# Turning projected queries in 32x32 blocks on VectorE and regrouping them by DMA, in place of TensorE turns

## The edit

The columns of the query weights are reordered on the host, so that a bank holds, within each quarter of 128 columns, 32 dimensions of each of the four heads. VectorE turns the bank in 32x32 blocks into `q_b`. SyncE writes `q_b` to a scratch in DRAM, waits, and reads it back in four transfers that put the blocks into place in `q_t`, now with the head as the innermost index. The two ScalarE copies and the four TensorE turns are gone; the squares wait for VectorE and read their head as four runs of 32 columns. The order of the weight loads on SyncE is interleaved with these transfers.

```diff
-        q_n = sb("q_n", [P, 2, R, P])
-        q_t = sb("q_t", [P, 2, R, P])
+        q_b = sb("q_b", [P, 2, R * P])
+        q_t = sb("q_t", [P, 2, P, R])
...
+            def turn_blocks(t):
+
+                n = t % 2
+                sp.wait_ge(s.q_blocked, t + 1)
+                after(sp, s.q_in_dma[n], 16 * NB * (t // 2))
+                sp.dma_start(q_dram[n], q_b[:, n, :]).then_inc(s.q_out_dma[n], 16)
+                sp.wait_ge(s.q_out_dma[n], 16 * (t // 2 + 1))
+                after(sp, s.s_done, t - 1)
+                blocks = q_dram[n].rearrange("(i c) (j f) -> j c i f", i=NB, j=NB)
+                for j in range(NB):
+                    sp.dma_start(q_t[NR * j:NR * j + NR, n].rearrange("p (i r) h -> p i (r h)", i=NB),
+                                 blocks[j]).then_inc(s.q_in_dma[n], 16)
...
+            load_wq(0)
+            load_wq(1)
+            load_wo(0)
+            load_wo(1)
+            for m in range(2, 6):
+                load_wq(m)
+            turn_blocks(0)
+            load_wo(2)
+            turn_blocks(1)
+            load_wo(3)
+            for i in range(NT):
+                g, j = i // B, i % B
+                last = g == G - 1
+                if i + 2 < NT:
+                    turn_blocks(i + 2)
+                if j == 0 and g:
+                    load_wo(4 * g + 3)
+                if j == 1 and not last:
+                    load_wq(4 * g + 6)
+                if j == 2 and not last:
+                    load_wo(4 * g + 4)
+                if j == 3 and not last:
+                    load_wq(4 * g + 7)
+                if j == 4 and not last:
+                    load_wo(4 * g + 5)
+                if j == 5 and not last:
+                    load_wo(4 * g + 6)
+                if j == 6 and g < G - 2:
+                    load_wq(4 * g + 8)
+                if j == 7 and g < G - 2:
+                    load_wq(4 * g + 9)
+                if last and j == 2:
+                    sp.wait_ge(s.wq_lo_done, 4 * G)
+                    sp.wait_ge(s.wo_lo_done, 4 * G)
+                    load_ff(0, 4)
...
-            def copy_q(t):
-                act.wait_ge(s.q_done, t + 1)
-                after(act, s.q_turned, t - 1)
-                copy(q_n[:, t % 2], pb[Q_BANKS[t % 2]][:]).then_inc(s.q_copied, 1)
-
             def square_q(t):
 
-                act.wait_ge(s.q_done, t + 1)
+                act.wait_ge(s.q_blocked, t + 1)
                 after(act, s.q_mean, t - 1)
                 after(act, s.q_squared, t)
                 if t == 0:
                     act.wait_ge(s.k_squared, 2 * B)
                 if t == LAST:
                     act.wait_ge(s.row_sums, 1)
+                heads = lambda a: a.rearrange("p (j h c) -> p h j c", j=NB, h=R)
                 for h in range(R):
-                    ins = act.activation(junk[:, bass.ts(h, P)], pb[Q_BANKS[t % 2]][:, bass.ts(h, P)], ACT.Square,
+                    ins = act.activation(heads(junk[:])[:, h], heads(pb[Q_BANKS[t % 2]][:])[:, h], ACT.Square,
                                          accum_out=q_ss[:, t % 2, h:h + 1])
                 ins.then_inc(s.q_squared, 1)
-
-            def save_q(t):
-                act.wait_ge(s.q_turned, t + 1)
-                after(act, s.s_done, t - 1)
-                copy(q_t[:, t % 2], pb[5][:]).then_inc(s.q_saved, 1)
...
-            copy_q(0)
             square_q(0)
-            save_q(0)
             save_values(B - 1)
-            copy_q(1)
             square_q(1)
...
                 exps(i)
                 if i >= 1:
                     save_p(i - 1)
-                if i + 1 < NT:
-                    save_q(i + 1)
                 if i + 2 < NT:
-                    copy_q(i + 2)
                     square_q(i + 2)
                 if i >= NT - 4:
                     if i == NT - 4:
...
+            def block_q(t):
+
+                dve.wait_ge(s.q_done, t + 1)
+                after(dve, s.q_out_dma[t % 2], 16 * (t // 2))
+                dve.transpose(out=q_b[:, t % 2, :].rearrange("p (j r h) -> p j h r", j=NB, h=R),
+                              in_=pb[Q_BANKS[t % 2]][:].rearrange("p (j h c) -> p j h c", j=NB, h=R)).then_inc(s.q_blocked, 1)
+
+            block_q(0)
             mean_q(0)
+            block_q(1)
...
                 scores(i)
                 if b >= 1:
                     ln_apply(2 + b, b - 1)
+                if i + 2 < NT:
+                    block_q(i + 2)
                 normalise(i)
...
-            def turn_q(t):
-                pe.wait_ge(s.q_copied, t + 1)
-                after(pe, s.q_saved, t)
-                for h in range(R):
-                    ins = pe.transpose(pb[5][:, bass.ts(h, P)], q_n[:, t % 2, h, :], ident[:])
-                ins.then_inc(s.q_turned, 1)
-
             def scores(t):
                 g, b = t // B, t % B
-                pe.wait_ge(s.q_saved, t + 1)
+                pe.wait_ge(s.q_in_dma[t % 2], 16 * NB * (t // 2 + 1))
                 after(pe, s.s_masked, t)
                 for h in range(R):
-                    ins = pe.matmul(pb[0][:, bass.ts(h, P)], q_t[:, t % 2, h, :], k_t[:, g, bass.ts(b, P)],
+                    ins = pe.matmul(pb[0][:, bass.ts(h, P)], q_t[:, t % 2, :, h], k_t[:, g, bass.ts(b, P)],
                                     start=True, stop=True)
...
             queries(0)
             values(B - 1, 0)
-            turn_q(0)
             values(B - 1, 1)
             queries(1)
...
-                if i + 1 < NT:
-                    turn_q(i + 1)
                 if i >= 2:
                     project_out(i - 2)
...
-        "wq_t": a["L0_xattn_q_proj_w"].reshape(G, R * P, KT, P).transpose(0, 2, 3, 1).reshape(G * KT, P, R * P),
+        "wq_t": a["L0_xattn_q_proj_w"].reshape(G, R, NB, NR, KT, P).transpose(0, 4, 5, 2, 1, 3).reshape(G * KT, P, R * P),
```

More of the change, by code:

```diff
@@ L42 @@
 RING = 6
+NR = 32
+NB = P // NR
 SELF_SCALE = float(P) ** -0.5
@@ L102, in __init__ @@
         self.q_done = sem("q_done")
-        self.q_copied = sem("q_copied")
+        self.q_blocked = sem("q_blocked")
         self.q_squared = sem("q_squared")
@@ L106, in __init__ @@
         self.q_rsqrt = sem("q_rsqrt")
-        self.q_turned = sem("q_turned")
-        self.q_saved = sem("q_saved")
         self.s_done = sem("s_done")
@@ L152, in __init__ @@
         self.x_dma = [sem(f"x_dma{i}") for i in range(2)]
+        self.q_out_dma = [sem(f"q_out_dma{i}") for i in range(2)]
+        self.q_in_dma = [sem(f"q_in_dma{i}") for i in range(2)]
 def after(eng, sem, value):
@@ L161, in build @@
 def build(nc, x_nat, x_cols, x_rows, ctx_t, mask, wq_t, wkv_t, wo_t, qn_w, kn_w,
-          gate_wt, gate_last, gate_bias, w1, b1_t, w2, b2, out):
+          gate_wt, gate_last, gate_bias, w1, b1_t, w2, b2, out, q_dram):
     with ExitStack() as stack:
@@ L304, in build @@
         hid = sb("hid", [P, 2, HALF_T])
-        cur[0] = at["q_n"]
+        cur[0] = at["q_b"]
         gate_b = sb("gate_b", [P, E, D])
@@ L423, in load_ff @@
                     sp.dma_start(raw[:, n % 4, :], (w1, w2)[w][e, k * P:(k + 1) * P, :]).then_inc(s.ff_dma[n % 4], 16)
-            load_ff(0, 4)
+            load_wq(0)
[33 more added lines that the diff above has]
+                    load_ff(0, 4)
             sp.wait_ge(s.s_done, NT)
@@ L1463 @@
     out = nc.dram_tensor("out", (B, P, D), F32, kind="ExternalOutput").ap()
-    build(nc, *aps, out)
+    q_dram = nc.dram_tensor("q_dram", (2, P, R * P), F32).ap()
+    build(nc, *aps, out, q_dram)
     r = run(nc, [arrays], core_ids=[0])
```

## What the kernel has to compute

```python
def _L0_xattn_ref(hidden_states, cross_attention_states, attention_mask, ...):
    n_rep = NUM_HEADS // NUM_KV_HEADS                      # 32 // 8 = 4
    q = (hidden_states @ q_proj_w.T).reshape(B, Q, 32, 128).transpose(0, 2, 1, 3)
    k = (cross_attention_states @ k_proj_w.T).reshape(B, KV, 8, 128).transpose(0, 2, 1, 3)
    v = (cross_attention_states @ v_proj_w.T).reshape(B, KV, 8, 128).transpose(0, 2, 1, 3)
    q, k = rmsnorm(q, q_norm_w), rmsnorm(k, k_norm_w)
    k, v = jnp.repeat(k, n_rep, axis=1), jnp.repeat(v, n_rep, axis=1)
    scores = jnp.einsum('bhqd,bhkd->bhqk', q, k) * scale + attention_mask
    attn = jax.nn.softmax(scores, axis=-1)
    out = jnp.einsum('bhqk,bhkd->bhqd', attn, v)
    return out.transpose(0, 2, 1, 3).reshape(B, Q, 32 * 128) @ o_proj_w.T

x = _layernorm(x + self_attention(x))
x = _layernorm(x + _L0_xattn_ref(x, ctx_4096, mask, ...))
x = _layernorm(x + _L0_ffn_ref(x, ...))
```

## Baseline

| | before |
|---|---|
| time, median of 3 | 819.25 us (817.87 to 819.75) |
| profiled execution | 819.46 us, its span 817.7 us |
| PE busy | 778.1 us (95%), 4006 instructions |
| VectorE (DVE) busy | 497.2 us (61%) |
| ScalarE (ACT) busy | 409.5 us (50%) |
| GpSimd (POOL) busy | 367.5 us (45%) |
| DMA | 40.19 MB, mean 49 GB/s, 15.0% of 16 engines |
| 240 to 700 us | PE 445.94, DVE 289.18, ACT 258.95, POOL 240.76 of 460 us; granted clock 0.99 |

### Its profile

The page is one execution under the profiler, slowest core; times in us unless marked ns, Lnnn a source line. Parts: engine busy times, 40 slices in busy tenths (PEclk is TensorE's granted clock), DMA queues, the critical chain, the costliest instruction groups (busy, mean ns, idle before and its releaser), DMA issues. The chain is left out here.

```text
span 817.7 us, 12326 instructions
## 1 busy us (share of the span) xinstructions
PE 778.1 (95%) x4006; PEld 656.2 (80%) x4006; DVE 497.2 (61%) x1078; ACT 409.5 (50%) x1563; POOL 367.5 (45%) x331
## 2 busy tenths in 40 slices
PE   6999999999999999999999999999999789499997
PEld 5788787888888888888888888888887668378885
DVE  6675431555656556565565666565567659994636
ACT  4465234565565656656565565656555533122221
POOL 5443425353644544635635536446234569900101
PEclk9999999999999999999999999999999989799999
DMA  9532001100100101001001011010010312200101
GB/s 304 178 128 78 14 14 52 40 26 27 53 27 26 50 4 53 26 27 51 27 26 53 13 41 53 1 52 27 1 52 1 117 52 87 80 1 1 52 0 52
DMA packets 23455, 40.19 MB, mean 49 GB/s; under 512 B 3040, under 2 KB 5216, under 8 KB 23392
## 3 DMA queue, kind: packets, MB, share of 16 engines
q1 hardware_dynamic: 23392, 39.41, 15.0%
HBM read 37.30 MB, written 2.10 MB: 48 GB/s over the span
## 5 line engine op out<-in xcount | busy, mean ns | idle before, releaser
L729 ACT ACTIVATE sx<-sx,neg_max 128x128 f32<-128x128 f32 x256 | 99.7, 390 | 164.2 <-DVE neg_max L970 164.2
L461 POOL TENSOR_TENSOR q_rstd<-q_ms,neghalf 128x4 f32<-128x4 f32 x64 | 64.6, 1009 | 229.0 <-DVE q_ms L956 228.9
L974 DVE RECIPROCAL rsum<-esum 128x4 f32<-128x4 f32 x64 | 11.4, 178 | 107.7 <-ACT sx L729 107.7
L986 DVE TENSOR_TENSOR x<-x,bank 128x512 f32<-128x512 f32 x64 | 44.0, 687 | 50.5 <-PE bank L1342 50.5
L1310 PEld LDWEIGHTS bank<-k_t,q_t 128*128 128x128 f32 x512 | 67.8, 193 | 7.2 <-ACT q_t L613 2.2
L1291 PE MATMUL bank<-wq_hi_a,x_hi 128*128 128x512 f32 x176 | 72.4, 412 | 0.0
L1340 PE MATMUL bank<-wo_hi_a,at_hi 128*128 128x512 f32 x176 | 72.4, 412 | 0.0
L965 DVE SCALAR_TENSOR_TENSOR sx<-bank,q_rstd,mask_sb 128x128 f32<-128x128 f32 x256 | 71.5, 342 | 0.0
L461 POOL TENSOR_TENSOR rstd<-ve,neghalf 128x1 f32<-128x1 f32 (+1 forms) x18 | 11.8, 654 | 132.5 <-DVE ve L925 126.8
L1310 PE MATMUL bank<-k_t,q_t 128*128 128x128 f32 x512 | 68.6, 278 | 1.9 <-ACT q_t L613 1.9
L1293 PE MATMUL bank<-wq_hi_a,x_lo 128*128 128x512 f32 x176 | 69.3, 394 | 0.0
(11 more groups left out here) (182 smaller groups left out, 2166.4 us busy)
## 6 DMA issues: line engine op xcount, KB each, us to landing
raw<-wq_t SPq DMA_DIRECT2D x32, 256.0 KB, 2.9
raw<-wo_t SPq DMA_DIRECT2D x32, 256.0 KB, 2.8
raw<-w SPq DMA_DIRECT2D x24, 256.0 KB, 2.7
cols<-x_cols SPq DMA_DIRECT2D x8, 256.0 KB, 3.0
ctx_raw<-ctx_t SPq DMA_DIRECT2D x8, 256.0 KB, 4.4
wk_raw<-wkv_t SPq DMA_DIRECT2D x8, 256.0 KB, 5.3
rows<-x_rows SPq DMA_DIRECT2D x8, 256.0 KB, 2.8
x<-x_nat SPq DMA_DIRECT2D x2, 1024.0 KB, 9.0
```

What stands on the lines that cost most here:

```text
L461: return pool.tensor_tensor(dst, src, neghalf[:, 0:n], ALU.pow)
L729: ins = act.activation(sx[:, h, :], sx[:, h, :], ACT.Exp, bias=neg_max[:, h:h + 1], accum_out=esum[:, h:h + 1])
```

## Expected

TensorE was taken as the limit of the 64 attention steps, with no idle time. 819 - 23 (turns) + 6 (4 to 5 at the start, 1 to 2 on late steps) = 802 us, range 796 to 822.

## Measured

Slower: a run takes 3.6% more time than it did.

| | before | after |
|---|---|---|
| time, median | 819.41 us (4 runs) | 848.8 us (846.67 to 849.76, 4 runs) |
| ratio | 1 | 1.0359, 95% interval 1.0335 to 1.0383 |
| span of the profiled execution | 817.7 us | 848.0 us |
| PE busy | 778.1 us, 4006 instructions | 806.5 us, 3750 instructions |
| VectorE, ScalarE busy | 497.2, 409.5 us | 565.3, 347.9 us |

The kernel became 3.6% slower. PE has 256 instructions fewer (the turns) and is 28 us longer busy. Where the loop spends it is seen in the timeline of PE over one step of the kernel after; the time that a stage takes up is the distance between starts.

What follows compares the result with a forecast made beforehand.

Steps and rivals of the forecast that it cites:

- The turns lie on the path and are worth 23 us.: In the 64 attention steps, TensorE's turns of the queries take 0.36 us each step, all on the path: 23 us saved.
- One VectorE operation fits into idle time.: In each step, the added 128x512 VectorE operation, 0.67 us, fits into the 1.72 us wait for the exponentials.
- The round trip of 7 to 9 us is hidden in the loop.: The queries' DRAM write and read back, 7 to 9 us, has some 10 us in the loop, one to three to spare.
- The start costs 4 to 5 us, since the round trip of step 1 is not covered there.: At the loop's start, only some 3.7 us of scores and projection cover 8 us of round trip: 4 to 5 us lost.
- The scores cost what they did.: In each step, the eight score matmuls stay at 1.05 us; the sum adds nothing for loading every fourth word.
- the strongest way to the slower side: Scores loading every fourth word stretch their 1.05 us by half: some 34 us, near 835 us; slower had chance 0.24.

## Review

### Why the prediction was wrong

The forecast was 802 us, 17 less than before; the kernel took 848.8, 29 more. The main cause: with the head innermost, the scores load their weights from every fourth word, and the eight score matmuls of a step take 1.66 us in place of 0.81. 64 steps at +0.85 us would be 54 us. With the stride alone taken out of the change (the scores then read neighbouring words, of other rows) the kernel took 802.4 us, so it was worth 46 us, and the stride alone put into the kernel before made that one 51.8 us slower. The other terms of the sum held: with neighbouring words the 60 steps from the fourth on took 458.4 us against 479.4, so 21 us less, and the start took some 5.5 us longer.

- *The turns lie on the path and are worth 23 us.* The mechanism was right. TensorE has no idle time in a step, and most of what is taken from it comes back: most steps with neighbouring words took 7.51 us against 7.92. At 0.41 us a step the turns were even worth a little more than the 0.36 us read between two starts.
- *One VectorE operation fits into idle time.* Right, though it took 1.11 us and not 0.67. It ran while VectorE would have waited for the exponentials, and what follows it was not later: 3.97 us behind the scores, 4.19 before. Its strided store made the difference: stored in order it took 0.72 us.
- *The round trip of 7 to 9 us is hidden in the loop.* Right: two landings of 2.0 us each, four issues in 1.75 us, about 6 us in all, 5 us ahead of its use. TensorE waited for it 2.1 us in the whole kernel.
- *The start costs 4 to 5 us, since the round trip of step 1 is not covered there.* The size was right by luck: from the first projection to the scores of the fourth step it took 4.6 us longer, of which waits are 2.9 us (5.85 against 2.94). The slow scores of three steps add 2.6 us and the turns that are gone take some 1.5 off, an estimate from 0.36 us each. The rest, some 0.6 us, goes with the clock: after the waits TensorE ran a while at the lower of its two levels, 1.2 GHz, and the granted clock was 0.61 from 146 to 150 us and 0.74 from 154 to 158 us, where the kernel before had one such dip, 0.65 from 142 to 146 us. And the round trip itself was waited for 2.12 us, at a place where the kernel before waited 1.92 us for ScalarE. The wait that grew, from 1.02 to 3.73 us, is for the probabilities: two weight loads stood behind the waits of the round trips in the same queue, and GpSimd and the softmax of step 1 waited for them. Issuing those loads earlier, on a version whose queries lie side by side, gave 3 us.
- *The scores cost what they did.* This is the step that failed. The sum carried the strided weight load at no cost. The risk was named as the strongest way to the slower side, at a stretch by half and 835 us, with about one chance in four; the load made the scores twice as long, and 64 x 0.85 us outweighs the turns by far. The 193 ns of a weight load and its place in the diff were there to be read: a strided access pattern on the operand of the limiting engine should have been a term of the sum, with the more likely outcome on the slow side.

What the load costs was then measured. For steps of 1, 2, 3, 4 and 8 words the eight scores take up 0.80, 0.85, 1.25, 1.66 and 1.70 us; from step 2 on that is 1.62 to 1.66 ns for each 16 bytes touched (the steps of 3 and 8 in one run each, with keys as the weights). The Trainium skill, page "SBUF — State Buffer", section "Door 1: The DMA port swizzle", says that SBUF is read in lines of 16 bytes, that at least two hits in a line are needed for full speed, and that each access to a new line pays. The runs agree with that: two words a line are nearly free, one a line doubles the time. The same place says that four float32 words can be stepped over for free; here a step of three words already takes 1.25 us and one of four pays in full, so the measurement decides.

The rival that landing transfers slow TensorE's reads fell: with neighbouring words and the same transfers the scores were as fast as before (0.80 us), and with no such transfers but strided words as slow as in the change (1.66 us).

One thing is left open. With neighbouring words as weights one step of each group is still longer (8.12 us against 7.51), where TensorE waits for the low part of the probabilities. VectorE is late there because its normalising of the probabilities takes 1.45 us in place of 0.69, while GpSimd splits output weights; that GpSimd causes it is not shown, as no run moved the splitting.

### What to carry to other kernels

Work may leave the limiting engine through DRAM and come back if there are two steps to hide it in, but the layout in which it comes back is part of the price: the float32 operand that TensorE loads as weights should have its words side by side, or at most every second one. Let whoever has idle time pay for the order: here small DMA pieces of 128 bytes (802.5 us) or a copy by ScalarE (804.4 us) made the same change 15 to 17 us faster than the kernel before, and with the start reordered 24.6 us faster (794.9 us). A strided access pattern on the busiest engine belongs in the sum with a price, not among the risks.

### What the runs showed of the hardware that was not expected

- A weight load of 128 columns of float32 took 193 ns with neighbouring words and 324 ns with every fourth; a step of eight words was hardly worse (331 ns), a step of two nearly free (200 ns).
- The other engines pay for a step of four words in SBUF too: VectorE's 32x32 turn of 128x512 took 1.11 us storing so and 0.72 us in order or at every second word; ScalarE's copy of 128x512 took 1.08 us storing so, 1.12 us reading so, and 0.58 us in order out of a PSUM bank.
- Transfers of 64 KB to DRAM in pieces of 128 bytes landed in 2.2 us, those of 256 KB in rows of 2 KB in 2.0 us: the size of the piece hardly showed in the latency. It showed in the DMA engines' busy share from 240 to 640 us, 44% against 33% at the same 103 GB/s.
- VectorE's scaling of a 128x512 float32 tile in SBUF by the reciprocal sums took 0.69 us in most steps and 1.45 us in each long step looked at, where GpSimd split weights beside it; that the one causes the other is not shown.
